# Spreading background steps by their work, and moving two sets of weight transfers, in a Mamba and FFN layer on 8 cores

## What was changed

Background steps were spread evenly by their number over the units of a stretch. Now each step has a share, worked out from its estimated work on TensorE, ScalarE and VectorE over the room that a unit leaves on that engine, and at least 0.1; a stretch's steps are spread evenly by the sum of shares. The two stretches (234 units with steps, 22 without) become one of 258 units, and the next begins two units later. The 64 pieces start at unit 244 instead of 0, and one takes 4 units instead of 7, with the clip and the cast in the fourth (r == 3). W_out is cast to bf16 by 16 transfers, one every 16 units of chunk 1, and not by one at unit 256. The load of a group waits for the stored rows of this group and not for those of all 16, for which `s_sust` is split into four.

```diff
--- before.py
+++ after.py
@@ -1,4 +1,5 @@
 import contextlib
+import itertools
 import numpy as np
 import concourse.bass as bass
 import concourse.mybir as mybir
@@ -46,20 +47,98 @@
 
 PROLOGUE = [("mod", 0), ("in", 0)]
 
-STRETCHES = [(GU - 22, [("in", 1), ("in", 2)]), (22, []),
-             (3 * GU, [("in", 3), ("in", 4), ("mod", 1), ("in", 5), ("rs", 0), ("out", 0), ("in", 6),
-                       ("out", 1), ("out", 2), ("in", 7), ("out", 3), ("out", 4)]),
-             (10, []), (GU - 10, [("out", 5), ("out", 6)])]
+STRETCHES = [(GU + 2, (1.7, 1.3, 1.0), [("in", 1), ("in", 2)]),
+             (3 * GU - 2, (2.6, 2.1, 1.0), [("in", 3), ("in", 4), ("mod", 1), ("in", 5), ("rs", 0), ("out", 0),
+                                            ("in", 6), ("out", 1), ("out", 2), ("in", 7), ("out", 3), ("out", 4)]),
+             (10, None, []), (GU - 10, (1.4, 1.0, 1.0), [("out", 5), ("out", 6)])]
 EPILOGUE = [("out", 7)]
-ORDER = PROLOGUE + [p for _n, ps in STRETCHES for p in ps] + EPILOGUE
+ORDER = PROLOGUE + [p for _n, _c, ps in STRETCHES for p in ps] + EPILOGUE
 BEFORE = {ORDER[i]: ORDER[i - 1] if i else None for i in range(len(ORDER))}
 
 
+def in_work(i):
+
+    pe = act = dve = 0.0
+    if 3 <= i < 11:
+        act += 1.0
+    if 4 <= i < 12 or 17 <= i < 25:
+        pe += 0.5
+    if i in (11, 25):
+        act += 1.2
+    if i in (13, 27):
+        act += 0.7
+    if i in (14, 28):
+        act += 0.6
+    if 16 <= i < 24:
+        act += 1.6 if i % 2 == 0 else 1.0
+    if 30 <= i < 34:
+        act += 1.6
+    dve += {12: 2.9, 13: 2.3, 15: 1.2, 16: 1.2, 26: 1.9, 27: 1.2, 29: 1.2, 30: 1.2}.get(i, 0.0)
+    if 34 <= i < 82:
+        pe += (2.1, 2.4, 1.4)[(i - 34) % 3]
+    if 35 <= i < 83 and (i - 35) % 3 == 0:
+        act += 0.95
+    if 36 <= i < 84 and (i - 36) % 3 < 2:
+        act += 0.6
+    if 37 <= i < 85 and (i - 37) % 3 < 2:
+        dve += 0.7
+    if i in (84, 85):
+        pe += 2.1
+    if i == 86:
+        act += 1.8
+    if 87 <= i < 103:
+        pe += 0.3
+    act += 0.7 * sum(1 for o in (88, 89, 90) if 0 <= i - o < G)
+    if 92 <= i < 108 and i % 2 == 0:
+        dve += 0.7
+    return pe, act, dve
+
+
+def out_work(i):
+
+    pe = act = dve = 0.0
+    if 4 <= i < 20 or i in (21, 22) or 37 <= i < 69 or 71 <= i < 103:
+        pe += 2.1
+    if 5 <= i < 21 and i % 2 == 1:
+        act += 0.7
+    if 9 <= i < 22 and (i - 9) % 4 == 0:
+        act += 1.0
+    if i == 22:
+        act += 1.2
+    if i in (24, 25):
+        act += 0.7
+    if 27 <= i < 37:
+        act += 1.5
+    if 38 <= i < 70 or (73 <= i < 105 and i % 4 == 1):
+        act += 0.7
+    if (6 <= i < 22 and i % 2 == 0) or (75 <= i < 107 and i % 4 == 3):
+        dve += 0.7
+    dve += {23: 1.9, 24: 1.2, 26: 1.2, 27: 1.2}.get(i, 0.0)
+    if 28 <= i < 36:
+        dve += 0.4
+    if 39 <= i < 71:
+        dve += 0.3
+    return pe, act, dve
+
+
+def share(p, i, room):
+
+    if p[0] == "mod":
+        return 1.3 if i < 24 else 0.5
+    if p[0] == "rs":
+        return 1.2
+    work = in_work(i) if p[0] == "in" else out_work(i)
+    return max(0.1, max(w / r for w, r in zip(work, room)))
+
+
 BESIDE = []
-for _n, _ps in STRETCHES:
+for _n, _room, _ps in STRETCHES:
     _all = [(p, i) for p in _ps for i in range(phase_steps(p))]
-    for _u in range(_n):
-        BESIDE.append(_all[len(_all) * _u // _n:len(_all) * (_u + 1) // _n])
+    _to = list(itertools.accumulate(share(p, i, _room) for p, i in _all))
+    _slots = [[] for _ in range(_n)]
+    for _x, _t in zip(_all, _to):
+        _slots[min(_n - 1, int(_t * _n / _to[-1]))].append(_x)
+    BESIDE += _slots
 
 
 FILLS = {"in": "AD" + "AD" + "ADD" * G + "A" + "A" * G,
@@ -94,7 +173,13 @@
 
 
 PIECES = [("w1", j) for j in range(HT)] + [("w2", j) for j in range(HT)]
-PIECE_UNITS = 7
+PIECE_FIRST = GU - 12
+PIECE_UNITS = 4
+
+
+def piece_turn(u):
+
+    return divmod(u - PIECE_FIRST, PIECE_UNITS) if u >= PIECE_FIRST else (-1, -1)
 
 
 def build_program():
@@ -274,7 +359,7 @@
     s_xn = sem("s_xn")
     s_th = sem("s_th")
     s_srst = [sem(f"s_srst{i}") for i in range(2)]
-    s_sust = sem("s_sust")
+    s_sust = [sem(f"s_sust{i}") for i in range(4)]
     s_xd = sem("s_xd")
     s_bcst = sem("s_bcst")
     s_sp = sem("s_sp")
@@ -347,7 +432,8 @@
             return
         if b[0] == "in":
             eng.wait_ge(s_du, 8 * (b[1] + 1))
-            eng.wait_ge(s_sust, 64 * (b[1] + 1))
+            for q in range(4):
+                eng.wait_ge(s_sust[q], 16 * (b[1] + 1))
         else:
             eng.wait_ge(s_fill, F0[b] + W2S + FT)
 
@@ -400,7 +486,7 @@
                 sp.wait_ge(s_evD, EMPTIED_N[F0[p] + PAIRS + 3 * (4 * j + 3) + 2])
                 sp.dma_start(out=g_hbm[c][4 * j:4 * j + 4, :, 2, t0:t0 + SEC].rearrange("g p t -> p g t"),
                              in_=r1[:, 4 * j * SEC:(4 * j + 4) * SEC].rearrange("p (g t) -> p g t", t=SEC)
-                             ).then_inc(s_sust, 16)
+                             ).then_inc(s_sust[j], 16)
             if i == 87:
                 sp.wait_ge(s_xd, s + 1)
                 sp.dma_start(out=bc_hbm[c][0, :, t0:t0 + SEC], in_=b_B).then_inc(s_bcst, 16)
@@ -432,7 +518,7 @@
             if i == 0:
                 wait_r1_free(sp, p)
                 if s == 0:
-                    sp.wait_ge(s_wo, 16)
+                    sp.wait_ge(s_wo, 16 * 16)
                 for k in range(2):
                     sp.wait_ge(s_ygst[k], 16 * (G // 2) * (CHUNK[s] + 1))
                 sp.wait_ge(s_t2st, 16 * in_before(p))
@@ -493,13 +579,11 @@
 
         def load_g(j):
             c, g = divmod(j, G)
-            if g == 0:
-                n = FIRST[c] + LENGTH[c] // SEC
-                sp.wait_ge(s_sust, 64 * n)
-                for k in range(2):
-                    sp.wait_ge(s_srst[k], 16 * 8 * n)
-                    sp.wait_ge(s_dlst[k], 16 * 4 * n)
-                    sp.wait_ge(s_dust[k], 16 * 4 * n)
+            s = FIRST[c] + LENGTH[c] // SEC - 1
+            sp.wait_ge(s_sust[g // 4], 16 * (s + 1))
+            sp.wait_ge(s_srst[g % 2], 16 * (8 * s + g // 2 + 1))
+            sp.wait_ge(s_dlst[g // 2 % 2], 16 * (4 * s + g // 4 + 1))
+            sp.wait_ge(s_dust[g // 2 % 2], 16 * (4 * s + g // 4 + 1))
             if j >= 2:
                 sp.wait_ge(s_yg, j - 1)
             sp.dma_start(out=r_g[j % 2][:, 0:4 * LENGTH[c]], in_=g_hbm[c][g].rearrange("p k t -> p (k t)")
@@ -546,7 +630,7 @@
             if u < NU:
                 for p, i in BESIDE[u]:
                     bg(p, i)
-            k, r = divmod(u, PIECE_UNITS)
+            k, r = piece_turn(u)
             if r == 0 and 1 <= k <= len(PIECES):
                 nm, col = PIECES[k - 1]
                 sp.wait_ge(s_pc, k)
@@ -797,12 +881,12 @@
             if u < NU:
                 for p, i in BESIDE[u]:
                     bg(p, i)
-            k, r = divmod(u, PIECE_UNITS)
-            if k < len(PIECES):
+            k, r = piece_turn(u)
+            if 0 <= k < len(PIECES):
                 if r == 2:
                     act.wait_ge(s_pl, 16 * (k + 1))
                     act.activation(pr_f, pr_f, AF.Identity, scale=64.0, bias=c_magic[:]).then_inc(s_pa, 1)
-                if r == 4:
+                if r == 3:
                     act.wait_ge(s_pv, k + 1)
                     if k >= 2:
                         act.wait_ge(s_pst[k % 2], 16 * (k // 2))
@@ -1034,8 +1118,8 @@
             if 1 <= u <= NU:
                 for p, i in BESIDE[u - 1]:
                     bg(p, i)
-            k, r = divmod(u, PIECE_UNITS)
-            if k < len(PIECES) and r == 4:
+            k, r = piece_turn(u)
+            if 0 <= k < len(PIECES) and r == 3:
                 dve.wait_ge(s_pa, k + 1)
                 dve.tensor_scalar(pr_f, pr_f, MAGIC - 128.0, MAGIC + 127.0, op0=OP.max, op1=OP.min
                                   ).then_inc(s_pv, 1)
@@ -1309,8 +1393,10 @@
                     if p == ("mod", 1) and (i < 3 or 7 <= i < 20):
                         k = i if i < 3 else i - 4
                         load_mod(8 + k, W0[p] + k)
-            if u == GU:
-                pool.dma_start(out=wout_bf, in_=W_out).then_inc(s_wo, 16)
+            if GU <= u < 2 * GU and (u - GU) % 16 == 0:
+                k = (u - GU) // 16
+                pool.dma_start(out=wout_bf[:, k * 1024:(k + 1) * 1024], in_=W_out[:, k * 1024:(k + 1) * 1024]
+                               ).then_inc(s_wo, 16)
             if 1 <= u <= NU:
                 v = u - 1
                 j, n = divmod(v, NS)
```

## The computation

```python
# x: (8, 4096, 1024); d_inner 2048, 16 states, dt rank 64, conv of 4 taps; FFN 1024 -> 4096 -> 1024
mod = silu(c) @ wmod                                  # sa, ca, ga, sb, cb, gb
h = layernorm(x) * (1 + ca) + sa
xn = layernorm(h) * gamma + beta
u, res = split(xn @ W_in + b_in)
u = silu(causal_conv4(u))
dt, B, C = split(u @ W_x)
delta = softplus(dt @ W_dt + b_dt)
# selective scan over the 4096 rows, for 2048 channels x 16 states
state = exp(delta * A) * state + delta * u * B ;  y = sum_n state * C + u * D
x = x + ga * ((y * silu(res)) @ W_out + b_out + h)
h = layernorm(x) * (1 + cb) + sb
hq = relu(quant(quant(h) @ quant(w1).T + quant(b1)))  # quant: round and clip to 8 bits
x = x + gb * (hq @ quant(w2).T + quant(b2))
```

## Baseline

| | us |
|---|---|
| median of 2 runs | 4259.4 |
| the profiled execution, its own time | 4259.3 |
| its span (slowest core) | 4257.8 |
| spans of the other cores | 4229.8 to 4254.6 |
| VectorE busy | 3599.2 (85%) |
| TensorE busy, mean granted clock 0.80 | 2804.4 (66%) |
| GpSimd busy | 2647.8 (62%) |
| ScalarE busy | 2492.4 (59%) |
| VectorE busy from 885 to 900 us (W_out is cast, chunk 1 begins) | 0.0 |
| from 860 to 960 us: landing of the loads `b_u<-xs` after issue, median | 41.9 |
| from 860 to 960 us: share of 16 DMA engines, queue of the casts (q0) | 29.6% |
| ScalarE from 250 to 900 us, waits for the loads of w1 and w2 pieces | 44.6 + 15.4 |
| VectorE from 885 to 1900 us, waits of the piece clip L1040 | 5.7 |
| VectorE from 3600 us on, waits of L976 for L1205 (output phases) | 47.9 |

### One profiled run, no edit

The page is one execution under the profiler, slowest core; times in us unless marked ns, Lnnn a source line. Parts: engine busy times, 40 slices in busy tenths (PEclk is TensorE's granted clock), DMA queues, the critical chain, the costliest instruction groups (busy, mean ns, idle before and its releaser), DMA issues.

```text
span 4257.8 us, 54585 instructions; the slowest of 8 cores (4229.8 to 4257.8 us)
## 1 busy us (share of the span) xinstructions
PE 2804.4 (66%) x11561; PEld 1077.4 (25%) x11792; DVE 3599.2 (85%) x3636; ACT 2492.4 (59%) x3348; POOL 2647.8 (62%) x2354
## 2 busy tenths in 40 slices
PE   3727557326647447557757588775758877795969
PEld 1202113002213112122322133332213323242424
DVE  1158888759899899989999899999999999999931
ACT  3366776746776665746566564655666464655632
POOL 1036665646676776767876677787668777565610
PEclk8958668558769558768978799897879988897989
DMA  9555446564434643363423446542344626353545
GB/s 177 151 167 155 139 141 188 147 133 133 124 119 152 157 126 119 125 232 109 150 87 116 148 127 191 175 156 84 108 156 128 184 83 203 111 160 125 164 136 159
DMA packets 245315, 611.53 MB, mean 144 GB/s; under 512 B 23904, under 2 KB 122688, under 8 KB 236672
## 3 DMA queue, kind: packets, MB, share of 16 engines
q1 hardware_dynamic: 238464, 579.40, 43.4%
q0 software_dynamic: 6528, 28.62, 4.6%
HBM read 499.96 MB, written 140.77 MB: 150 GB/s over the span
## 4 chain that ended last, share of the span: by engine, by line
PE 29%; issue 24%; DVE 19%; ACT 15%; DMA 8%; SPq 2%; POOL 2%; DVEq 1%; ACTq 0%; another core or an unknown queue 0%; POOLq 0%
DVE b_h L1060 10%; PE ps_w L1231 9%; ACT ps_dA L780 6%; DVE r_bt L1024 4%; PE ps_w L1245 4%; PE ps_w L1205 4%; PE ps_w L1145 3%; PE ps_w L1139 3%; PE ps_y L1274 3%; DMA r_w<-wout_bf 2%; POOL r_tmp L1330 2%; ACT b_s L687 1%; ACT b_u L683 1%; DMA b_u<-xs 1%; ACT b_s L662 1%
## 5 line engine op out<-in xcount | busy, mean ns | idle before, releaser
L1330 POOL TENSOR_TENSOR r_tmp<-b_h,b_C 128x1024 bf16<-128x1024 f32 (+1 forms) x1280 | 2226.0, 1739 | 954.0 <-DVE r_bt L1024 879.1
L1060 DVE TENSOR_TENSOR_SCAN b_h<-ps_dA,st_h,r_bt 128x1024 f32<-128x1024 f32 (+1 forms) x1280 | 2449.6, 1914 | 132.4 <-ACT ps_dA L780 105.2
L780 ACT ACTIVATE ps_dA<-r_g,c_A 128x1024 f32<-128x1024 bf16 (+1 forms) x1280 | 1206.9, 944 | 779.7 <-DVE b_h L1060 770.0
L1274 PE MATMUL ps_y<-r_tmp,c_eye 128*128 128x512 bf16 x1987 | 779.5, 460 | 845.6 <-POOL r_tmp L1330 694.9
L1024 DVE TENSOR_TENSOR r_bt<-r_g,b_B 128x1024 bf16<-128x1024 bf16 (+1 forms) x1280 | 745.8, 583 | 9.9 <-DMA b_B<-bc_hbm 9.5
L1326 POOL COPY st_h<-b_h 128x1 f32<-128x1 f32 x1024 | 397.7, 388 | 416.9 <-DMA b_C<-bc_hbm 192.8
L1274 PEld LDWEIGHTS ps_y<-r_tmp,c_eye 128*128 128x128 bf16 x2048 | 181.5, 101 | 1294.1 <-issue 1191.3
L1231 PE MATMUL ps_w<-b_t,r_w 128*128 128x512 bf16 x2007 | 485.3, 389 | 21.3 <-ACT b_t L733 18.8
L1245 PE MATMUL ps_w<-b_u,r_w 128*128 128x512 bf16 x2009 | 471.5, 381 | 2.1
L1139 PE MATMUL ps_w<-b_u,r_w 128*128 128x512 bf16 x882 | 230.7, 406 | 79.2 <-DVE b_s L903 72.0
L1231 PEld LDWEIGHTS ps_w<-b_t,r_w 128*128 128x128 bf16 x2048 | 203.8, 100 | 275.8 <-issue 48.0
(11 more groups left out here) (158 smaller groups left out, 2583.4 us busy)
## 6 DMA issues: line engine op xcount, KB each, us to landing
r_w<-w2q_bf SPq DMA_DIRECT2D x144, 512.0 KB, 4.4
r_w<-win_bf SPq DMA_DIRECT2D x112, 640.0 KB, 4.6
r_w<-w1q_bf SPq DMA_DIRECT2D x128, 512.0 KB, 3.8
r_g<-g_hbm SPq DMA_DIRECT2D x48, 1024.0 KB, 6.1
g_hbm<-b_u SPq DMA_DIRECT2D x128, 256.0 KB, 2.5
r_w<-wout_bf SPq DMA_DIRECT2D x64, 512.0 KB, 4.7
b_u<-xs SPq DMA_DIRECT2D x32, 512.0 KB, 8.1
g_hbm<-b_s SPq DMA_DIRECT2D x128, 128.0 KB, 4.0
```

What stands on the lines that cost most here:

```text
L780: act.activation(ps_dA[u % 2][:, 0:t], r_g[j % 2][:, 0:t], AF.Exp, scale=c_A[:, g * NS + n:g * NS + n + 1]).then_inc(s_dA, 1)
L1060: dve.tensor_tensor_scan(r_h[u % 3][:, 0:t], ps_dA[u % 2][:, 0:t], r_bt[u % 3][:, 0:t], st_h[:, col:col + 1], op0=OP.mult, op1=OP.add).the ...
L1274: mm = pe.matmul(ps_y[:, hh * 512:(hh + 1) * 512], c_eye[:], r_tmp[v % 4][:, hh * 512:(hh + 1) * 512], start=(n == 0), stop=False)
L1330: pool.tensor_tensor(r_tmp[v % 4][:, 0:t], r_h[v % 3][:, 0:t], b_C16[:, o:o + t], OP.mult).then_inc(s_tmp, 1)
```

## Forecast, written ahead of the run

VectorE was taken to set the pace from first scan to last, so only its idle time could shrink. Sum: 4259 - 29 - 40 - 24 - 10 + 14 = 4170 us, range 4110 to 4225.

## Measured

Run time went up by 2.1%.

The changed kernel takes 4359.0 us (median of 11 runs) and the kernel before 4264.4 us (10 runs): ratio 1.0211, 95% interval 1.0179 to 1.0244. It is slower by about 95 us, where 4170 us had been forecast; whether it is slower by over 2% the interval leaves open. Some executions ran at a lower clock on one die: the ratios leave them out, the medians do not, and where a kernel had many of them its profiled execution is given in place of the median.

The account below looks back on a forecast made before the run.

Parts of the forecast that it names:

- the term for the clip waits left in chunk 1: Chunk 1, VectorE at the piece clips: waits of 5.7 us for some 27 pieces were taken as 15 with 64 pieces.
- a gain of 40 us: Piece clips behind ScalarE: moving pieces out of chunk 0, where VectorE waited 63.8 us, was counted as minus 40 us net.
- no work was added: First scan to last: VectorE, busy 3599.2 of 4257.8 us, keeps all its work, so gain comes only from its idle time.
- The W_out term: Start of chunk 1: sixteen cast transfers should leave about 10 us of the 38.8 us wait on the decay, minus 29.
- The gain of chunk 0: Chunk 0: minus 40 us from clip waits and minus 24 from filling 22 empty scans and giving heavy steps more scans.
- Two smaller terms: Waits on th and dl in chunk 0, minus 24 us, and on output-phase matmuls in the last chunk, some 10 less.
- Minus 24: Chunk 0: waits on th and dl, 39.1 and 32.5 us, cut by a third by filled units and work-based spreading.
- Minus 10: Last chunk: VectorE's waits on the output phases' matmuls cut by some 10 us.
- The squeezed starts: Phase starts: first load and first use about one scan apart; 1 us lost at each of 14 phases, plus 14.
- The other side: Squeezed starts stall 14 phases by 8 us (112), denser pieces add 50 in chunk 1: near 4318 us; over 2% slower 0.04.

## Afterwards

### Why the prediction was wrong

**The main cause: the clip was moved to one unit behind the scaling.** The change to four units a piece also moved the clip on VectorE, with the cast, from two units behind the scaling on ScalarE to one. ScalarE does a unit's scaling last, about when VectorE reaches the clip, and whatever ScalarE is late by is passed on to VectorE, behind whose clip the next injection and scan stand. In chunk 1 VectorE waited 122.3 us for the scaling, against 5.7 us before. With clip and cast one unit later and the pieces at the same units and density, the kernel took 4254.2 us instead of 4359.0; with nothing but the one unit taken from the kernel before, that went from 4259 to 4330 us. The step of the prediction that failed is the term for the clip waits left in chunk 1, "with 64 pieces I take 15": it scaled the old wait (5.7 us for 27 pieces) by the number of pieces, and never asked whether the distance between the two halves of a piece had stayed. It had not, as the diff shows where r == 4 turns into r == 3. The term measured 122.3 us. With clip and cast one unit later it was 27.7 us. Over both chunks, what was counted as a gain of 40 us was a loss: clip waits rose from 69.5 to 137.5 us.

**That no work was added was right.** VectorE was busy 3597.3 us after and 3599.2 before, and only idle time changed.

**The W_out term was right: minus 29 forecast, minus 33.5 measured** in the first 32 scans of chunk 1, with the 16 transfers put alone into the kernel before. (In the changed kernel itself these 32 scans took only 16 us less, 138.0 against 154.1, as VectorE waited 18.6 us for clips there, 11.8 of them behind a squeezed load of x.) Beside the one cast of 8 MB of float32 the four 512 KB loads of x had landed 38.6 to 46.8 us after their issue; ScalarE's wait for them fell from 41.3 to 6.7 us. The Trainium skill, in "DMA: Bandwidth & Descriptors", section "Queues, rings and completion order", says that each DMA engine takes turns between the queues it has work for, packet by packet. The turns themselves no trace here shows. What the trace before shows fits them: from 850 to 900 us, with cast and loads under way together, the queue of the casts took 70.0% of the engines and the queue of the loads 23.9%, so the loads landed late but weren't shut out.

**The gain of chunk 0 was there, and smaller.** Removing the clip waits (63.8 us) and spreading the steps by work, over the 22 empty units as well, was put at minus 64 in all, with the clips' own work (25.8 us for 37 of them) moved out besides; chunk 0 took 55.7 us less. Nearly all of it came with the pieces: with these alone put back it was 48.3 us longer. The clip waits fell by 48.6 us, but waits for the decay rose from 27.3 to 50.3 us. Of these one was 25.7 us, at the squeezed load of section 1's x.

**Two smaller terms rested on waits outside the chunks they were meant for.** Minus 24 was a third of 39.1 and 32.5 us that VectorE waited for the tanh and the logarithm of the input phase from 150 to 900 us. The first scan is at 241.9 us, and before it, from 150 to 242 us, lie

```profile
DVE b_u L911 <- ACT b_u L683: 32.5, 8, 12.3
DVE b_s L903 <- ACT b_s L662: 31.7, 8, 4.2
```

which the change doesn't touch. In chunk 0 the same two waits were 7.4 us in all. With the pieces left in their old units the change made chunk 0 shorter by 7.4 us too, where 24 had been counted. Minus 10 was taken from 47.9 us that VectorE waited for matmuls of the output phases from 3600 us on. From 3600 to 4070 us, where the last scan ends, they were

```profile
DVE b_x L976 <- PE ps_w L1205: 5.9, 6, 3.1
```

and from 4070 us on

```profile
DVE b_x L976 <- PE ps_w L1205: 42.0, 8, 21.6
```

so only 5.9 us lay in the last chunk, and it became 14.7 us longer.

**The squeezed starts were seen and mis-sized.** Steps without work got a share of 0.1, so that a phase's loads and their first use came together. I had put it at plus 14. With those steps at 0.8 the kernel took 38 us less, nearly all in chunks 2 to 4, which the change had made 57.8 us slower; 20 us of that stay unexplained. 11.5 of the last chunk's 14.7 us went with it.

**The other side named both places, and one of the two reasons.** The case given against the forecast had squeezed starts (112 us), more waits from denser pieces (50 us), and a time of 4318. The starts cost 38 us, as the kernel with its first steps at 0.8 shows, and the waits of the pieces 105. These came from the distance between scaling and clip and not from the density, which was the same in the kernel with the clip one unit later. That 4318 was nearer to 4359 than 4170 is thus partly luck. The chance of 0.04 for slower by over 2% was far too low for a case whose second half only needed the diff to be read unit by unit.

### What to carry to other kernels

When a schedule is packed tighter, list for each handover between two engines how many units lie between producer and consumer before and after; a handover that waited 5.7 us in a chunk at a distance of two units (27 pieces) waited 122.3 us at one (61 pieces), more than all that the packing gained, as each engine does this program's instructions in order and passed its delays on. Steps that do no work can still be the room in which a load lands, so a cost model that gives them next to nothing takes that room away. A wait can be scaled with the number of operations, if at all, only as long as their distance stays. And before a part of a wait is counted as a gain, its window has to end where the stretch ends that the change touches.

### What the runs showed that I had not expected

The clip wait was 2.4 us apiece both in the changed kernel (a piece each 4 units, 122.3 us over 51 waits) and in the kernel before with the earlier clip (each 7 units, 51.4 us over 21). Fewer clips waited at the lower density, 21 of 27 against 51 of 61, but a wait cost the same. That holds for chunk 1; in chunk 0 of the kernel with the earlier clip a wait was 3.5 us (117.1 us over 33).

In chunk 0 of that kernel a unit less also cost 53 us more of clip waits, 117.1 us against 63.8, though ScalarE's waits for the piece loads hardly moved there (60.0 us before, 55.4 after that edit): there, too, the distance between the engines set part of the wait, and not the loads alone.
